# Loading a graph-attention kernel's target rows two rounds ahead, apart from its source rows

**Profiler page.** One profiled execution on the slowest core, in us unless ns is written; L12 is line 12 of the kernel. 1 busy time (PEld: TensorE's weight loads), 2 busy tenths in 40 slices (PEclk: granted clock), 3 DMA queues, 4 the chain that ended last, 5 costly groups with the idle time before them and its releaser, 6 DMA issues.

```text
span 11565.5 us, 168218 instructions
## 1 busy us (share of the span) xinstructions
PE 6676.4 (58%) x35048; PEld 4917.8 (43%) x35048; DVE 5331.4 (46%) x23215; ACT 4253.4 (37%) x9423; POOL 6480.2 (56%) x5862
## 2 busy tenths in 40 slices
PE   5666665860185037732222788853338886445999
PEld 3333333860184026622121566632226664333666
DVE  5666666982396246644343444421113332112555
ACT  5666665430042025533223444421114443112444
POOL 5666665677677756677777233356654445664000
PEclk8777777985597568855555999965559997556999
DMA  4555554656555655567777677766658886445988
GB/s 151 175 176 176 173 178 156 182 166 213 187 191 175 211 182 172 168 172 188 195 195 188 220 237 232 235 192 157 153 143 265 264 269 165 58 58 133 294 287 277
DMA packets 2016189, 2199.65 MB, mean 190 GB/s; under 512 B 235717, under 2 KB 1404889, under 8 KB 2009712
## 3 DMA queue, kind: packets, MB, share of 16 engines
q1 hardware_dynamic: 1698698, 1822.96, 47.8%
q0 software_dynamic: 308896, 372.55, 16.0%
q10 hardware_dynamic: 8390, 2.21, 0.1%
HBM read 1093.42 MB, written 1119.97 MB: 191 GB/s over the span
## 4 chain that ended last, share of the span: by engine, by line
DMA 30%; SPq 10%; issue 9%; DVE 4%; POOL 2%; PE 1%; ACT 1%; POOLq 0%; DVEq 0%; ACTq 0%
DMA bXd<-agg_d 14%; DMA agg_d<-dO,fOI 12%; SPq L659 4%; SPq L657 2%; DMA agg_d<-dO,dOI 2%; DVE aO L2020 2%; SPq L524 2%; POOL bO L912 1%; DMA bO<-in_edge_attr_dram 1%; DVE bXd L1993 1%; SPq L615 1%; DVE eE L2014 1%; POOL agg_d L903 1%; SPq L607 0%; PE ps L1367 0%
## 5 line engine op out<-in xcount | busy, mean ns | idle before, releaser
L903 POOL DMA_INDIRECT agg_d<-dO,fOI x784 | 1211.0, 1545 | 656.0 <-ACT dO L1096 420.6
L965 POOL DMA_INDIRECT bXs<-x_d,fGI x784 | 814.5, 1039 | 1034.3 <-DMA x_d<-aH 804.3
L1410 PE MATMUL ps<-aS,W1X 128*128 128x512 f32 x2352 | 1245.4, 611 | 210.1 <-DMA eET<-eaT_d 209.1
L1423 PE MATMUL ps<-W,aT 128*128 128x128 f32 x9408 | 1177.9, 287 | 195.4 <-ACT aS L1130 195.4
L1096 ACT COPY dO<-ps 128x128 f32<-128x128 f32 (+1 forms) x1176 | 318.4, 271 | 2624.9 <-DMA agg_d<-dO,fOI 1648.2
L1993 DVE TENSOR_TENSOR bXd<-bXd 128x512 f32<-128x512 f32 (+1 forms) x588 | 421.4, 717 | 1787.3 <-DMA bXd<-agg_d 1787.3
L1423 PEld LDWEIGHTS ps<-W,aT 128*128 128x128 f32 x9408 | 1143.1, 202 | 219.3 <-ACT aS L1130 218.2
L1377 PE MATMUL ps<-bO,bNE 128*128 128x128 f32 x1568 | 573.3, 474 | 1143.4 <-ACT dO L1096 1127.1
L1136 ACT ACTIVATE aT<-ps,BNT,BNS 128x512 f32<-128x512 f32 x1176 | 873.5, 775 | 635.6 <-PE ps L1411 631.7
L1195 PE MATMUL ps<-aT,W 128*128 128x512 f32 x1176 | 826.6, 810 | 393.7 <-DVE aT L1587 393.6
L1377 PEld LDWEIGHTS ps<-bO,bNE 128*128 128x128 f32 x1568 | 383.4, 306 | 1323.9 <-issue 906.8
(11 more groups left out here) (285 smaller groups left out, 17462.7 us busy)
## 6 DMA issues: line engine op xcount, KB each, us to landing
agg_d<-zeros SPq DMA_DIRECT2D x788, 256.0 KB
bXd<-agg_d SPq DMA_DIRECT2D x784, 256.0 KB
agg_d<-zeros SPq DMA_DIRECT2D x394, 290.0 KB, 4.3
bXd<-agg_d SPq DMA_DIRECT2D x392, 290.0 KB
x_d<-aO SPq DMA_DIRECT2D x392, 256.0 KB
x_d<-aH SPq DMA_DIRECT2D x392, 256.0 KB, 5.6
aX<-x_d SPq DMA_DIRECT2D x392, 256.0 KB
msg_d<-bXs SPq DMA_DIRECT2D x147, 512.0 KB, 2.7
```

Source lines behind the costliest of these rows:

```text
L903: pool.indirect_dma_start(agg_d[m][u % 2], bass.IndirectOffsetOnAxis(ap=index, axis=0), dO[:, u, 0:AW[m]], None, bounds_check=agg_last, oo ...
L965: pool.indirect_dma_start(fX[:, s, u, 0:C], None, gin_in[m], bass.IndirectOffsetOnAxis(ap=fGI[:, s, u:u + 1], axis=0), bounds_check=n_last ...
L1410: pe.matmul(z, W1X[:, m, h * P:(h + 1) * P], eHT[:, k, :], start=True, stop=False)
L1423: mm = pe.matmul(ps[6 + k][:, j * P:(j + 1) * P], eZ[:, k, h, j * P:(j + 1) * P], W2[:, m, h, :], start=(h == 0), stop=(h == 1))
```

**Old kernel.**

| | us |
|---|---|
| median of 3 runs | 11571.64 (11564.44 to 11582.96) |
| the profiled execution's own time | 11567.11 |
| its span in the trace | 11565.5 |
| busy: TensorE / VectorE / ScalarE / GpSimd | 6676.4 / 5331.4 / 4253.4 / 6480.2 |
| mean granted clock of TensorE | 0.748 of full speed |

**Computes.**

```python
h = x @ W
s = h @ a_src
d = h @ a_dst
e = leaky_relu(s[src] + d[dst])
w = exp(e - segment_max(e, dst)[dst])
alpha = w / (segment_sum(w, dst)[dst] + EPS)
out = segment_sum(alpha[:, None] * h[src], dst) + b      # self loops are added to the edges
x = x + sigmoid(out)                                       # for each of the three layers
```

**Modification.** The target rows get a semaphore of their own, `l_pd`, and a load function of their own. In round i SyncE asks at the head for the source rows of round i+1 alone. Behind the load of the indicator rows it asks for the target rows of round i+2, after it has waited for the target rows of round i to have landed and for VectorE to have finished round i-2, whose buffer they take. Ahead of the rounds the target rows of rounds 0 and 1 are asked for. TensorE waits for both semaphores.

```diff
         l_in = sems("l_in", 2)
+        l_pd = sems("l_pd", 2)
...
-                def load_rows_of(i, rr, m=m):
-                    s = rr % 2
+                def load_sources(i, s):
                     sp.dma_start(bXs[:, s, :, :], by_round(xs_d, i)).then_inc(l_in[s], 16)
+
+                def load_targets(i, rr, m=m):
                     own = [xhc_d, x1c_d, x2c_d][m]
                     rows = by_round(own, i)[:, :, C:2 * C] if m == 0 else by_round(own, i)
-                    sp.dma_start(pXd[:, rr, :, :], rows).then_inc(l_in[s], 16)
+                    sp.dma_start(pXd[:, rr, :, :], rows).then_inc(l_pd[rr % 2], 16)
 
                 def p2_round(i, rr, h, m=m):
                     s, r = rr % 2, m * R + i
                     if inside(i + 1):
                         if past(i - 1):
                             sp.wait_ge(p_ag, 2 * r)
-                        if past(i - 3):
-                            sp.wait_ge(p_o, 2 * (r - 2))
                         sp.sem_inc(s_gate, 1)
-                        load_rows_of(i + 1, (rr + 1) % 4)
+                        load_sources(i + 1, 1 - s)
                     if inside(i):
                         if past(i - 2):
                             sp.wait_ge(p_rw, 2 * (r - 1))
                         sp.sem_inc(s_gate, 1)
                         sp.dma_start(pIN[0:U, s, :], ind_d[bass.ds(i, 1), :, :].rearrange("o u n -> (o u) n")
                                      ).then_inc(l_ix[s], 16)
+                        if inside(i + 2):
+                            sp.wait_ge(l_pd[s], 16 * row_sets(m, s, h))
+                            if past(i - 2):
+                                sp.sem_inc(s_gate, 1)
+                                sp.wait_ge(p_o, 2 * (r - 1))
+                            sp.sem_inc(s_gate, 1)
+                            load_targets(i + 2, (rr + 2) % 4)
...
-                load_rows_of(0, 0)
+                load_sources(0, 0)
+                for i in range(2):
+                    load_targets(i, i)
                 p_rounds(sp, p2_round)
...
                     if inside(i):
-                        pe.wait_ge(l_in[s], 32 * (m * RS[s] + h + 1))
+                        pe.wait_ge(l_in[s], 16 * row_sets(m, s, h))
+                        pe.wait_ge(l_pd[s], 16 * row_sets(m, s, h))
```

**Predicted.** VectorE was taken to set the pace in the first two second passes, a GpSimd, ScalarE and VectorE ring in the third. 11572 less about 4 us gave 11568 us; range 11540 to 11590 us.

**Effect.** Change in run time: +0.14%.

| | before | changed |
|---|---|---|
| median, us | 11579.71 (11560.58 to 11599.00, 36 runs) | 11596.04 (11576.91 to 11610.80, 36 runs) |
| ratio to before | | 1.0014, 95% interval [1.0009, 1.0019] |
| span of the profiled execution, us | 11565.5 | 11586.3 |

The changed kernel is 16 us slower, 0.14%. The 36 runs of before have a median 8 us above that of the first three, so only 16 of the 24 us between 11572 and 11596 belong to the change.

The account below looks back on a forecast made before the run.

Parts of the forecast that it names:

- The wait for the target rows goes away: First two second passes: TensorE's idle time until target rows land, 68.9 and 48.1 us, 117 us together, should mostly shrink.
- It is worth 0 to 10 us, since VectorE sets the pace: First two second passes: VectorE is 95% and 96% busy, its idle time 19 and 13 us; gain 0 to 10 us.
- The third second pass gains nothing: Third second pass: target rows end no TensorE wait and nothing in the chain is a load, so 0 us.
- Its ring: Third second pass: chain over GpSimd, ScalarE (168.2 us waiting for GpSimd) and VectorE's scan (132.9 us of TensorE's waiting).
- Two short waits on SyncE each round, for things done by then; the bytes are the same: SyncE, each round: what the change adds, waits already satisfied and no extra bytes; no time was counted for it.
- The strongest rival: Target load mixes with source rows and scatter; VectorE waits 0.3 us more in 98 rounds, 30 us, 11600 us; slower 0.08.

Follow-up runs that it names:

- run 22: Not a follow-up run: part of "loops that run 22 to 94 times", the number of turns of SyncE's loops; it has no measured time or ratio.

**Why the prediction was wrong.**

**The wait for the target rows goes away: right.** The forecast said that most of the 117 us for which TensorE stood idle until the target rows landed would shrink. After the change no such wait is left, and the source rows end one wait of 0.9 us.

**It is worth 0 to 10 us, since VectorE sets the pace: right, as far as the runs can tell.** VectorE is busy for 95% to 97% of a long stretch of each of the first two second passes, before and after. With both kernels ended behind the third second pass, the changed one took 4989.25 us against 4992.07: 2.8 us less, with 5 runs of each that overlap. Removing 117 us of waits of an engine that is not the bottleneck gave 2.8 us or nothing.

**The third second pass gains nothing: right.** Its ring over VectorE, GpSimd and ScalarE has the same waits to 0.3 us.

**"Two short waits on SyncE each round, for things done by then; the bytes are the same": the step that failed.** The forecast put what is added on SyncE at nothing. It weighed what the added instructions do where they stand, and not what they do to the code behind them. They made SyncE's program 46 instructions longer (1445 to 1491) ahead of a network that the change doesn't touch. That shift is the main cause of the measured 16 us: 46 idle semaphore increments on SyncE, which shift the second network's SyncE code by as much in the old kernel, with every load at its old place, made it slower by 25 us (ratio 1.0022 [1.0013, 1.0031]), and the changed kernel with 210 more, which bring the later code to 256 instructions behind its old place, took as long as the old kernel (0.9996 [0.9987, 1.0005]). The other parts of the change cost nothing that can be measured: with the target rows on a semaphore of their own but loaded where they were, the kernel took 11569.07 us against 11578.52 (0.9993 [0.9984, 1.0002]), and the kernel with 210 more increments still had the moved load.

**The strongest rival was the wrong one.** It had the moved load collide with the scatter in 98 rounds, for 30 us. In a stretch of 410 us of the first layer's second pass VectorE's waits for the scatter fell instead, for its two buffers (us in total, times, longest) from

```profile
DVE bOI L1861 <- DMA x_d<-bO,bOI: 5.8, 9, 1.3
DVE bOI L1861 <- DMA x_d<-aT,bOI: 2.8, 5, 1.1
```

to

```profile
DVE bOI L1871 <- DMA x_d<-bO,bOI: 3.8, 4, 1.4
...
DVE bOI L1871 <- DMA x_d<-aT,bOI: 1.4, 4, 0.4
```

The rival had the direction right, by luck: its 11600 us lies near the measured 11596, its mechanism played no part, and its step of 28 us above the 11572 of the start is not the 16 us measured. The forecast itself said 4 us faster. The sum started from 11572 us, the median of 3 runs, where 36 runs gave 11580; from that start the forecast would be 11576, and the measured time is 20 us above it. The range ended at 11590 us, and had no room for a cause that it didn't name.

**How the place acts is open.** SyncE has gaps of some 0.1 us at fixed places of its program. Shifted by 46 instructions, the one in the loop of the second scatter moves from a store of zeros to the load of messages (0.045 to 0.132 us ahead of it), and the one in the first dense stage leaves its loop, while one enters the loop of the second dense stage. Summed by their medians over the instructions of a loop that wait for nothing, over all turns and all six loops, the gaps are the same within 2 us before and after the change, so it isn't their total that costs the 16 us. Nor does the time follow them by stage. From the start of each stage's loop on SyncE to the next (the first from VectorE's first instruction of the second network, the last to the end), mean and extremes in us of three profiles with the code at its old place (the kernel before, the one with the semaphore split alone, the change with 210 increments) and of three with it 46 further on (the change, the change with its semaphores made last, the kernel before with 46 increments), and the gaps in one turn of the loop in single profiles (22 turns in a scatter, 94 in a dense stage):

```
                  old place                     46 further on                 gaps, before and changed
first scatter     1407.5 (1404.2 to 1411.2)     1417.9 (1404.7 to 1433.9)     4.11   4.08
first dense       1265.7 (1259.5 to 1272.6)     1270.4 (1268.9 to 1271.9)     1.42   1.19
second scatter    1004.0 (1000.3 to 1010.7)     1012.5 (1008.1 to 1019.6)     2.12   2.07
second dense      1039.0 (1037.8 to 1040.2)     1037.9 (1036.8 to 1038.9)     1.14   1.40
third scatter      904.0 (898.8 to 910.5)        902.4 (897.5 to 909.6)       0.40   0.40
third dense        964.6 (959.0 to 972.9)        967.6 (961.5 to 972.0)       1.38   1.38
```

The second dense stage, whose gaps grew most, isn't slower, and the first dense stage, whose gaps shrank, isn't faster. The second scatter is longer by 8.5 us in the mean, but the later message load makes at most 24 times 0.087 us, 2.1 us, of that directly, and in each of the six profiles TensorE waits for that load in one round of the stage at most. The three profiles of a group scatter so much that their ranges overlap in every stage. In the first network the loops behind the edit are shifted too, by 5 to 35 places, and there nothing was lost. That the rest comes from transfers which start a little later and then share the DMA queues in another way is only argued, and which other shifts cost time was not tried.

What SyncE does in these gaps was not measured either. They stand 128 instructions apart with the labels left out, 128 instructions of 64 bytes are 8192 bytes, and that is the size of the packets on one of the two instruction queues. But a gap isn't such a transfer each time: in the 94 turns of the first dense stage's loop before the change, each with its gap of 0.118 us, the trace has two packets on the instruction queues.

The Trainium skill, "Runtime: NRT & Kernel Launch", section "Instruction fetch mechanics", says that an engine's instruction memory is refilled in blocks of 256 instructions, and that the cost of crossing such a boundary is mostly hidden. In these traces the gaps recur at half that distance, and each shows as some 0.1 us between instructions that wait for nothing; that they are such crossings is not shown.

**What to carry to other kernels.**

A wait is worth what it takes off the engine that sets the pace: 117 us of TensorE's waits were worth 2.8 us at most by the medians, because VectorE was at 96%. In a program with hand-ordered engines an edit also moves all code behind it on the same engine; when a change of 0.1% to 0.2% shows up in a stage that nobody edited, compare the lengths of the engines' programs, and put idle instructions where that engine waits anyway, in the old kernel and in the new one, before the edit is blamed or praised. Here the change with 210 idle instructions, 256 added in all, is as fast as the kernel before, and the change without them is 16 us slower.

**What the runs showed of the hardware.**

The place of SyncE's code alone moved an 11.6 ms kernel by 0.22%, 25 us, with each instruction of the slower stages the same. SyncE pauses for some 0.1 us (0.118 to 0.142 us in place of 0.03 to 0.06) at places a multiple of 128 instructions apart, in every turn of loops that run 22 to 94 times, and always at the same instruction. And 512 KB a round, asked for a round earlier on the same queue, cost the second passes nothing that the profile or the time shows.
